# First FFN's weights loaded in place of their low parts, and the low parts made by GpSimd alone

## The edit

The weights are loaded as a whole into `w0`, whose memory is the same as that of `wlo`: the allocation of `w0` is closed before `wlo` is allocated. All eight loads are issued without a wait, each with a semaphore of its own. ScalarE still copies an eighth per tile to `whi`. The low parts are cut into sixteen pieces of 745 columns, all subtracted in place by GpSimd: the first eight at the same places of the attention's list as before, the other eight behind the attention, its last root and the memset. VectorE's stage "split" is gone. TensorE waits for the first three pieces before the first FFN (which hold the columns of the shared FFN and the router) and for all sixteen before the experts.

```diff
 SPLIT = W0COLS // T
-HALF = SPLIT // 4 * 2
+LOW = SPLIT // 2
 NT0 = -(-((TOKENS * K0 - E0) // P + E0) // 4) * 4
...
         whi = sb("whi", [P, W0COLS], F32R, stack=f0w)
+        wraw = ExitStack()
+        w0 = sb("w0_sb", [P, W0COLS], stack=wraw)
+        wraw.close()
         wlo = sb("wlo", [P, W0COLS], F32R, stack=f0w)
         att0 = ExitStack()
-        raw0 = sb("raw0", [P, 2, SPLIT], stack=att0)
         ctxk = sb("ctxk", [P, T * CKV], stack=att0)
...
-        ld_w0 = [sem(f"ld_w0_{n}") for n in range(2)]
+        ld_w0 = [sem(f"ld_w0_{n}") for n in range(T)]
         ld_v = [sem(f"ld_v_{n}") for n in range(3)]
...
             "sub", "exp", "v", "PT", "PTe", "pv", "rec", "o", "oT", "oTe", "y", "res",
-            "k0T", "k0Te", "kT", "kTe", "q1", "q2", "q", "split_hi", "split_lo", "split_lo2", "xnT", "xnTe", "vT")}
+            "k0T", "k0Te", "kT", "kTe", "q1", "q2", "q", "split_hi", "split_lo", "xnT", "xnTe", "vT")}
...
             for t in range(T):
-                if t >= 2:
-                    sp.wait_ge(AT["split_lo"], t - 1)
-                    sp.wait_ge(AT["split_lo2"], t - 1)
-                sp.dma_start(raw0[:, t % 2, :], a["w0"][:, t * SPLIT:(t + 1) * SPLIT]).then_inc(ld_w0[t % 2], 16)
+                sp.dma_start(w0[:, col(t, SPLIT)], a["w0"][:, t * SPLIT:(t + 1) * SPLIT]).then_inc(ld_w0[t], 16)
                 if t < 2:
...
+            def split_low(u):
+
+                pool.wait_ge(AT["split_hi"], u // 2 + 1)
+                g.tensor_tensor(wlo[:, col(u, LOW)], w0[:, col(u, LOW)], whi[:, col(u, LOW)], ALU.subtract
+                                ).then_inc(AT["split_lo"], 1)
+
             def attention(layer):
...
-                        pool.wait_ge(s["split_hi"], t + 1)
-                        g.tensor_tensor(wlo[:, col(t, SPLIT, HALF)], raw0[:, p, 0:HALF], whi[:, col(t, SPLIT, HALF)],
-                                        ALU.subtract).then_inc(s["split_lo"], 1)
+                        split_low(t)
...
             g.memset(h0[:, :, FS0:FTS * P], 0.0).then_inc(padded, 1)
+            for u in range(T, 2 * T):
+                split_low(u)
...
-                        act.wait_ge(ld_w0[p], (t // 2 + 1) * 16 if isinstance(t, int) else (t - p + 2) * 8)
-                        s_.activation(whi[:, col(t, SPLIT)], raw0[:, p, :], ACT.Copy).then_inc(s["split_hi"], 1)
+                        act.wait_ge(ld_w0[t], 16)
+                        s_.activation(whi[:, col(t, SPLIT)], w0[:, col(t, SPLIT)], ACT.Copy).then_inc(s["split_hi"], 1)
                     elif stage == "qk":
...
                             norm_factors(0, 1)
-                    elif stage == "split":
-
-                        dve.wait_ge(s["split_hi"], t + 1)
-                        v.tensor_tensor(wlo[:, col(t, SPLIT, SPLIT - HALF, HALF)], raw0[:, p, HALF:SPLIT],
-                                        whi[:, col(t, SPLIT, SPLIT - HALF, HALF)], ALU.subtract).then_inc(s["split_lo2"], 1)
                     elif stage == "o":
...
-                attention_order(dve, step, ((("o", -1), ("q", 3), ("kbd", 2), ("xn", 4), ("split", -1), ("softmax", 1), ("res", -1)),
+                attention_order(dve, step, ((("o", -1), ("q", 3), ("kbd", 2), ("xn", 4), ("softmax", 1), ("res", -1)),
                                             (("o", -1), ("xn", 3), ("kbd", 2), ("softmax", 1), ("res", -1)))[layer])
...
-                pe.wait_ge(AT["split_lo"], T)
-                pe.wait_ge(AT["split_lo2"], T)
+                pe.wait_ge(AT["split_lo"], -(-OFF_E // LOW))
                 pe.wait_ge(AT["res"], T + 1)
...
                 pe.wait_ge(F["hlo"], T - TAIL0)
-
+                pe.wait_ge(AT["split_lo"], 2 * T)
```

## What the kernel has to compute

```python
x = x + tanh(g_xattn[0]) * L0_xattn(layernorm(x), ctx, ctx)      # rms norm, rope, causal softmax, 16 heads
x = x + tanh(g_ffn[0]) * L0_ffn(layernorm(x))                    # 8 experts, 2 per token, and a shared FFN
x = x + tanh(g_xattn[1]) * L1_xattn(layernorm(x), ctx)
x = x + tanh(g_ffn[1]) * L1_ffn(layernorm(x))                    # 32 low-rank experts, 4 per token

# L0_ffn, h: the 1024 x 256 normalised tokens
scores = softmax(h @ gate_weight.T)
topk_w, topk_i = group_limited_topk(scores)
g = einsum('th,nfh->ntf', h, gate_w); u = einsum('th,nfh->ntf', h, up_w)
e = einsum('ntf,nhf->nth', silu(g) * u, down_w)
routed = einsum('nth,tn->th', e, wmat)
shared = silu(h @ sh_gate_w.T) * (h @ sh_up_w.T) @ sh_down_w.T
```

## The kernel as it stood

| what | before |
|---|---|
| median of three runs | 502.93 us |
| the profiled execution's own time | 500.79 us |
| its span, granted clock | 499.0 us, 0.915 |
| TensorE matmul busy | 418.2 us (84%) |
| VectorE busy | 297.8 us (60%) |
| ScalarE busy | 210.5 us (42%) |
| GpSimd busy | 194.3 us (39%) |
| HBM read / written | 47.20 / 12.58 MB |

### One profiled run, no edit

The page is one execution under the profiler, slowest core; times in us unless marked ns, Lnnn a source line. Parts: engine busy times, 40 slices in busy tenths (PEclk is TensorE's granted clock), DMA queues, the critical chain, the costliest instruction groups (busy, mean ns, idle before and its releaser), DMA issues.

```text
span 499.0 us, 10503 instructions
## 1 busy us (share of the span) xinstructions
PE 418.2 (84%) x3350; PEld 323.3 (65%) x3351; DVE 297.8 (60%) x766; ACT 210.5 (42%) x509; POOL 194.3 (39%) x194
## 2 busy tenths in 40 slices
PE   0769877587899999777996999959999999989693
PEld 0336655266899989546784887637777777757572
DVE  3677997558466663895775106815555565544555
ACT  1216655221244441255553665525555555542221
POOL 2276832102544404763311100554434344305773
PEclk9977888558899998997999999958999999999978
DMA  8702331020244426219100689622343344512443
GB/s 294 259 0 63 124 125 61 0 87 0 60 114 117 113 72 254 78 52 373 75 3 1 215 291 326 233 61 88 105 122 109 105 126 110 111 63 80 124 136 95
DMA packets 29314, 60.17 MB, mean 121 GB/s; under 512 B 5430, under 2 KB 18958, under 8 KB 28902
## 3 DMA queue, kind: packets, MB, share of 16 engines
q1 hardware_dynamic: 23526, 44.06, 25.9%
q0 software_dynamic: 5760, 15.74, 12.7%
HBM read 47.20 MB, written 12.58 MB: 120 GB/s over the span
## 4 chain that ended last, share of the span: by engine, by line
PE 66%; DVE 15%; issue 5%; ACT 4%; DMA 4%; POOL 4%; SPq 0%; DVEq 0%; ACTq 0%; POOLq 0%
PE S L1605 8%; PE b L1561 7%; PE b L1624 4%; PE b L1616 4%; PE b L1598 4%; PE b L1355 3%; POOL got L587 3%; PE T L1341 2%; PE S L1408 2%; PE T L1611 2%; PE S L1332 2%; PE b L1408 2%; PE S L1410 2%; PE S L1409 2%; PE S L1577 2%
## 5 line engine op out<-in xcount | busy, mean ns | idle before, releaser
L577 POOL DMA_INDIRECT rin<-row_table,token_of x48 | 46.0, 957 | 61.8 <-PE b L1598 57.8
L587 POOL DMA_INDIRECT got<-sorted_y,slot x48 | 47.5, 989 | 51.1 <-DMA sorted_y<-ysb 19.0
L1605 PE MATMUL S<-Wf,rT 128*64 x192 | 40.6, 336 | 1.9 <-ACT rT L776 1.1
L1213 DVE TENSOR_TENSOR hs<-S,gs 128x176 f32<-128x176 f32 x48 | 16.4, 342 | 42.3 <-ACT gs L779 42.3
L1605 PE MATMUL S<-wG,rT 128*64 128x176 f32 x192 | 40.8, 337 | 0.0
L1561 PE MATMUL b<-rawx 128*128 128x176 f32 (+1 forms) x192 | 39.9, 345 | 0.6 <-ACT Asf L738 0.6
L1561 PEld LDWEIGHTS b<-rawx 128*128 128x128 f32 x192 | 29.6, 189 | 7.4 <-ACT Wf L744 3.8
L577 POOL DMA_INDIRECT r_in<-row_table,token_of x24 | 23.0, 958 | 28.0 <-PE b L1506 24.9
L373 POOL TENSOR_TENSOR Kbd<-kT,consts_sb 128x1024 f32<-128x1024 f32 x14 | 26.7, 1906 | 17.1 <-PE S L1332 17.1
L1605 PEld LDWEIGHTS S<-Wf,rT 128*64 128x64 f32 x192 | 23.2, 141 | 11.4 <-issue 10.9
L1624 PE MATMUL b<-Wf,rdT 128*64 x96 | 29.2, 386 | 1.4 <-ACT rdT L782 1.4
(11 more groups left out here) (274 smaller groups left out, 1179.5 us busy)
## 6 DMA issues: line engine op xcount, KB each, us to landing
rawx<-in_wexp SPq DMA_DIRECT2D x32, 496.0 KB, 4.7
sorted_y<-ysb SPq DMA_DIRECT2D x48, 128.0 KB, 1.7
raw<-in_w SPq DMA_DIRECT2D x8, 745.0 KB, 4.1
sorted_y<-r_y SPq DMA_DIRECT2D x24, 128.0 KB, 1.7
V<-in_vbd SPq DMA_DIRECT2D x2, 1088.0 KB, 12.7
V<-in_vbd SPq DMA_DIRECT2D x1, 2176.0 KB, 8.5
X<-in_x SPq DMA_DIRECT2D x1, 1024.0 KB, 7.9
row_table<-xn_all SPq DMA_DIRECT2D x1, 1024.0 KB, 5.7
```

Of the source, the lines that this page charges most:

```text
L577: g.indirect_dma_start(dst[:, n % NIN, :], None, row_table[:, :], bass.IndirectOffsetOnAxis(ap=L.token_of[:, n:n + 1], axis=0)).then_inc(l ...
L587: g.indirect_dma_start(dst[:, t % NGOT, k * C:(k + 1) * C], None, sorted_y[0:L.NT * P, :], bass.IndirectOffsetOnAxis(ap=L.slot[:, k * T + ...
L1605: ins = mm(S2h[b][r * GR:(r + 1) * GR, h * I1:(h + 1) * I1], rT[:, b, h * P + r * GR:h * P + (r + 1) * GR], w, start=True, stop=True)
```

## Timing with the edit

Change in run time: -1.2%.

The changed kernel took 498.46 us (median of 20 runs, 490.07 to 501.51), the kernel before 502.75 us beside it (20 runs, 495.72 to 510.69). The ratio is 0.9884 with a 95% interval of 0.9845 to 0.9923, so about 5.8 us less, and clear of the noise. The executions of both kernels fall into faster and slower ones, and the ratios in this document compare the faster ones alone, while the medians are of all of them (here 4.3 us apart). A second comparison of the same two kernels gave 494.60 against 501.69 us, ratio 0.9920 (0.9864 to 0.9975).

The account below looks back on a forecast made before the run. VectorE was taken to set the first attention's end, with TensorE and GpSimd limiting the steady gain. 502.9 - 5.5 + 0.5 gave 497.9 us; predicted was 497.5 us, with 491.5 to 503 us for 8 times in 10.

Parts of the forecast that it names:

- The sum that was written out: Whole kernel: 502.9 us less 5.5 us in the first attention plus 0.5 us of contention, 497.9 us.
- The cause of the gain: First attention: five of VectorE's eight wlo subtractions stand in the chain, 7.89 us together; the change takes all eight off VectorE.
- Its size: First attention: ends about 5.5 us earlier, as not all 7.89 us come back.
- 2 us in three steady tiles: First attention's steady stretch: 2 us of 3.32 us counted; at most about 2.2 us before TensorE or GpSimd takes over.
- 3.5 us behind them: Two long subtractions, 2.54 and 2.03 us, between TensorE's finished work and the next softmax: about 3.5 of 4.57 us gained.
- GpSimd's other eight subtractions hidden but for half a microsecond: Behind the first attention: 14.2 us of GpSimd subtractions hidden, except about half a microsecond of contention with VectorE.
- strongest way to the other side: Next stage: eight normalisations in the chain each lose about 1.4 us beside GpSimd; 11 us lost, ending at about 508 us.
- Everything later only moves earlier: All stages after GpSimd's eight subtractions behind the first attention: they only move earlier.

## Looking back

### Why the prediction was right, and where its steps missed

Predicted were 497.5 us (491.5 to 503 us, 87% for a change within 2%), measured 498.46 us beside 502.75 us, ratio 0.9884. The sum that was written out gave 497.9 us. The direction and the size hold, but three of the steps missed, by some 2.5, 4 and 8 us, and their errors cancelled, so that the number came out so close is in part luck. The gain comes from the first attention, which is 9.5 us shorter because VectorE no longer makes the eight subtractions; of these, 7.7 us are lost again in the second attention at half clock.

**The cause of the gain: right.** The step was that VectorE's subtractions stand in the chain of the first attention; the waits of the loads were counted at nothing. With VectorE's half of the subtractions put back alone, and the whole loads and the low parts in place kept, the kernel took 506.27 us against 494.60 us for the change, and the first attention took 77.1 us against 67.9 us. This is the main cause of the measured gain: some 9 us less in the first attention, from eight subtractions that VectorE no longer makes.

**Its size: too small.** The step counted 5.5 us: 2 us in three steady tiles (those in which one tile follows the other at an even distance), held down by GpSimd's and TensorE's busy time, and 3.5 us behind them. The distance from one tile's statistics to the next fell from 6.37 and 6.15 us (VectorE's half back) to 5.38 and 5.37 us (change), 1.8 us in only two tiles, all of it at a granted clock of 1.00. GpSimd's own work shrank with it, so its busy time before was no cap. In the next four tiles the kernel with VectorE's half back took 23.8 us (58.62 to 82.42) and the change 17.75 us (55.02 to 72.77), 6.0 us less. A part of that is the clock: 0.86 in the 23.8 us and 1.00 in the 17.75 us, which is worth at most 3.3 us (an estimate: 14% of 23.8 us, as if TensorE led throughout). In the change TensorE does lead there, busy 16.10 of 17.75 us, with no subtraction of VectorE between its pieces of work. The pair of steps for `q` on GpSimd, first with VectorE's half back, then in the change (ns):

```profile
L539 POOL TENSOR_TENSOR q<-xn,sinq x16: 446/692/1146, 15.3 to 54.9; 128x128 f32<-128x128 f32 x16
```

```profile
L539 POOL TENSOR_TENSOR q<-xn,sinq x16: 445/450/697, 14.5 to 52.4; 128x128 f32<-128x128 f32 x16
```

The prediction set subtractions of up to 2.54 us beside GpSimd against one of 1.10 us. But those of 1.10 us ran beside GpSimd too, beside its short products for `q`; with GpSimd idle it was 0.93 us. In the kernel before:

```profile
61.20 2.08 POOL L373 TENSOR_TENSOR Kbd<-kT,consts_sb 128x1024 f32<-128x1024 f32 x1
61.45 2.62 DVE L995 TENSOR_TENSOR wlo<-raw,whi 128x746 fp32r<-128x746 f32 x1
...
67.92 0.93 DVE L995 TENSOR_TENSOR wlo<-raw,whi 128x746 fp32r<-128x746 f32 x1
```

**GpSimd's other eight subtractions hidden but for half a microsecond: too small.** They ran for 14.1 us beside the next stage. Here is that stage in the change, in order of time, and below it one of the eight by itself:

```profile
78.63 14.11 POOL L524 TENSOR_TENSOR wlo<-w_sb,whi 128x745 fp32r<-128x745 f32 x8
...
80.62 1.62 DVE L843 TENSOR_SCALAR xn_all<-X,mv,root  x1
82.17 0.41 DVE L1036 TENSOR_TENSOR xlo<-b,xhi 128x256 f32 x1
...
82.50 1.51 DVE L843 TENSOR_SCALAR xn_all<-X,mv,root  x1
```

```profile
82.06 1.81 POOL L524 TENSOR_TENSOR wlo<-w_sb,whi 128x745 fp32r<-128x745 f32 x1
```

Five of the normalised tiles took 1.5 to 1.6 us and not 0.4 us, while `xlo`, one of whose two inputs is in PSUM, kept its 0.41 us. They weren't slowed evenly but held up: GpSimd began a new subtraction at 82.06, 83.82, 85.60, 87.38 and 89.17 us, and the five tiles ended at 82.24, 84.01, 85.78, 87.56 and 89.36 us, each 0.18 or 0.19 us later. The sixth beside GpSimd, which began at 90.52 us, shortly before the next change at 90.94 us, took only 0.59 us. So a tile waited until the subtraction that was running on GpSimd ended. Whether shorter pieces on GpSimd would make these waits shorter was not tried.

With these eight subtractions left out the stage up to the router's first maxima took 16.8 us against 19.5 and 20.1 us, so about 3 us were lost. That is the mechanism which the prediction named as its strongest way to the other side, with 11 us; five tiles were hit and not eight, each by 1.1 to 1.2 us, and of these 5.7 us about half did not reach the end of the stage. The whole part from the first normalised tile to the experts came out level (45.0 us before, 46.3 and 43.8 us in the change): what was lost was won back as the long low stretch of the clock was no longer in it. With VectorE's half of the subtractions back, where neither the eight subtractions nor the long low stretch are there, it took 41.4 us. When GpSimd's eight subtractions were made to wait until the tiles were written, the kernel took 501.46 us: the router's operations then waited instead. The Trainium skill, VectorE: DVE Perf Modes, section "Two Vector instructions with no wait between them", speaks of a second SBUF read interface of VectorE that is shared with GpSimd, and through which it reads the second input where two are in SBUF, and the input in a mode with two ports. The traces agree where they can tell: the operations with two inputs in SBUF waited (1.67 us and not 0.20 us in the router), the subtraction with one of its inputs in PSUM did not (0.41 us), nor did the statistics of one input (0.43 us beside GpSimd). The normalisation, with one tile as its input, did wait; in which mode it ran the traces don't show.

**"Everything later only moves earlier": wrong.** The change began its second attention 9.4 us earlier than the kernel before and was level with it 32 us later. The granted clock was 0.66 there and not 0.99: half speed (1.2 GHz in place of 2.4) from 192 to 218 us. The second attention took 74.5 and 73.9 us, against 66.5, 66.6 and 66.5 us in three traces of the kernel before: 7.7 us more in the mean. The kernel with VectorE's half put back has the same loss (76.0 us) without the gain, and was 1.5% slower than the kernel before (ratio 1.0149, 1.0066 to 1.0231). So the removal of VectorE's work didn't bring the low clock; in the traces it goes with what those kernels share, the weights loaded whole and their low parts made in place. In the change as in the others the low stretch began when TensorE came from the last, gappy steps of the shared FFN (7.58 us busy in the 10 us before it, in the second trace of the change), and it stayed low although TensorE was then busy for 27.9 of 30 us.

The Trainium skill, TensorE: Matmul & The Clock Gate, section "What's actually happening", has the clock follow how busy TensorE has recently been, with half and full rate as its two levels. The two levels are seen here (a matmul on wkv takes 1057 or 589 ns), but a TensorE that is busy 27.9 of 30 us at half rate doesn't bear out that activity alone brings the clock back.

Not settled is why the whole loads move the low stretch: whether the traffic of the first 37 us, its absence later, or a shift of the work before it. No run separates these. The kernel before comes out of the same gappy steps at full clock. Its last pause in them is 1.34, 1.34 and 1.33 us; in four of the five traces with whole loads it is 1.94 to 2.30 us, but in the first trace of the change only 1.39 us, so the length of the pause alone doesn't decide it. Nor does the place in the span: the kernel with VectorE's half back began its second attention at 199.1 us at half clock, and the second trace of the kernel before at 201.1 us at full clock. The chip isn't excluded either: four of the five traces with whole loads come from one chip, two of the three of the kernel before from another, and for the first pair it isn't known.

### What to carry to other kernels

Work taken off the engine that leads a software pipeline can bring more than its own time in the chain (9 us for 7.9 us here, in part at a better clock), as the engine beside it gets faster too. Moved to GpSimd in one block, it made VectorE's normalisations wait, and its two-input SBUF operations where the block was put later: each until the running GpSimd instruction ended. Before a lead is counted to the end, look at the granted clock of every later stage in several traces of both kernels: 7.7 of 9.5 us went there. An experiment that undoes one half of a change, and keeps the other, tells which half a loss belongs to: with VectorE's half back the loss stayed and the gain was gone.

### What the runs showed of the hardware that had not been expected

- The place of TensorE's long low clock was the same in all traces of one kernel, and another in its relatives: 82 or 86 to 106 or 110 us in three traces of the kernel before, between 190 and 226 us in five of kernels that load the weights whole. It was worth 8 us in the second attention, and in the router's stage at most about 4 us (45.0 us with it, 41.4 us without).
- Beside a GpSimd subtraction of 1.77 us, a VectorE operation on 128 x 32 numbers in SBUF took 1.67 us and not 0.20 us, and a conversion of 128 x 64 numbers 1.41 us and not 0.20 us. VectorE's maxima on small tiles in SBUF kept their 0.15 us.
- Such an operation ends with the GpSimd instruction that it meets: six normalised tiles in a row ended 0.17 to 0.19 us after GpSimd began its next subtraction, whether they had taken 1.62 or 0.59 us.
- It goes both ways: GpSimd's product for `q` took 692 ns in the median in the kernel with VectorE's subtractions beside it, and 450 ns in the one without.
